# Slot loops written out with registers filled ahead, and the stretch between two slot stages in five parts

## The diff under test

It writes all 42 slots out on every engine, with no loop, and reads all 42 numbers of a stage into registers ahead of its first slot, in two halves of 21. GpSimd takes a slot's destinations straight from `early`, without the add into `dest`. Six of the eight late filter pieces are squared by VectorE after the four bias adds ahead of the first slots, and ScalarE takes their tanh ahead of its slots. The stretch between the two stages is cut into parts of 2, 2, 4, 4 and 4 tiles instead of four parts of 4. The add of `beta` goes behind the returns.

```diff
+    MIXED = [(0, 2), (2, 2), (4, 4), (8, 4), (12, 4)]
+    NM = len(MIXED)
+    EARLY_PIECES = 6
...
-        def run_slots(engine, step, depth, fetch=None):
-            held = [None]
-            def one(s, lo, hi, i, h):
-                step(s, lo, hi, i, h % RING, held[0] and held[0][h % UNROLL:])
-            def peeled(s):
-                if fetch is not None and s % UNROLL == 0:
-                    held[0] = fetch(s)
-                one(s, s, s, s // RING, s % UNROLL)
-            for s in range(LOOP_FROM):
-                peeled(s)
-            with engine.Fori(LOOP_FROM // UNROLL, LOOP_TO // UNROLL) as i:
-                if fetch is not None:
-                    held[0] = fetch(i * UNROLL)
-                for h in range(UNROLL):
-                    one(i * UNROLL + h, ...)
-            for s in range(LOOP_TO, MAIN + depth):
-                peeled(s)
+        def all_slots(table, kind, largest):
+            half = MAIN // 2
+            return window(table, kind, 0, 0, half, largest) + window(table, kind, half, 0, MAIN - half, largest)
+        def run_slots(step, depth, held=None):
+            for s in range(MAIN + depth):
+                step(s, s, s, s // RING, s % RING, held)
...
# SyncE, both layers
-                run_slots(sp, step, 0, lambda s: window(slot_row, ENG.SP, s, 0, UNROLL, E * RUN - P))
+                run_slots(step, 0, all_slots(slot_row, ENG.SP, E * RUN - P))
# GpSimd: return of a slot
-                def settle(s, lo, i, h):
-                    pool.wait_ge(early_ready[l], s + 1)
-                    if lo >= RING:
-                        pool.wait_ge(row_out[l][h], 16 * i)
-                    G.tensor_tensor(dest[:, h:h + 1], early[:, bass.ds(s, 1)], fill_rows[:, 0:1].bitcast(i32),
-                                    ALU.add).then_inc(dest_ready[l], 1)
...
-                            out=expert_out, out_offset=bass.IndirectOffsetOnAxis(ap=dest[:, h:h + 1], axis=0),
+                            out=expert_out, out_offset=bass.IndirectOffsetOnAxis(ap=early[:, s:s + 1], axis=0),
...
# GpSimd: beta
-            for g in range(NG):
-                xg = xres[:, g * GT:(g + 1) * GT, :]
-                steps.inc(G.tensor_tensor(xg, xg, beta[:, :].unsqueeze(1).to_broadcast([P, GT, D]), ALU.add))
-            steps.wait()
             return_rows(0)
+            for t0, n in MIXED:
+                xg = xres[:, t0:t0 + n, :]
+                steps.inc(G.tensor_tensor(xg, xg, beta[:, :].unsqueeze(1).to_broadcast([P, n, D]), ALU.add))
+            steps.wait()
...
# ScalarE, first mixture
-            first_up_weights(0)
-            run_slots(act, step0, DOWN, lambda s: window(slot_expert, ENG.Activation, s, -UP, UNROLL + UP, E - 1))
+            held = first_up_weights(0)
+            for k in range(EARLY_PIECES):
+                act.wait_ge(squared, k + 1)
+                nc.scalar.activation(late_piece(k), late_piece(k), ACT.Tanh).then_inc(filtered, 1)
+            run_slots(step0, DOWN, held)
...
             def first_up_weights(l):
-                first = window(slot_expert, ENG.Activation, 0, 0, UP, E - 1)
+                half = MAIN // 2
+                held = window(slot_expert, ENG.Activation, 0, 0, half, E - 1)
                 for s in range(UP):
-                    up_weights(l, 0, s, first[s])
+                    up_weights(l, 0, s, held[s])
+                return held + window(slot_expert, ENG.Activation, half, 0, MAIN - half, E - 1)
...
# VectorE, after each of the four bias adds
+                for k in ((0,), (1, 2), (3,), (4, 5))[g]:
+                    square_piece(late_piece(k))
...
# SyncE gathers, VectorE combines, GpSimd scales, ScalarE and TensorE turn and project by MIXED:
-            for g in range(NG):
-                combine(0, g, xagg)
-                layer_stats(xagg, g * GT, mix_stats)
+            for m, (t0, n) in enumerate(MIXED):
+                combine(0, m, t0, n, xagg)
+                layer_stats(xagg, t0, mix_stats, n)
...
# TensorE, first layer-1 products: part 1 is turned as soon as part 0 is projected
+                if m == 0:
+                    turn_mixed(1, MIXED[1][1], MIXED[1][0])
# TensorE
-                run_slots(pe, step, DOWN, lambda s: window(slot_expert, ENG.PE, s, -DOWN, UNROLL - DOWN, E - 1))
+                run_slots(step, DOWN, all_slots(slot_expert, ENG.PE, E - 1))
```

More of the change, by code:

```diff
@@ L160, in gnn_moe_gnn_moe_kernel @@
         early = sb("early", [P, SLOTS], i32)
-        dest = sb("dest", [P, RING], i32)
+        dest = sb("dest", [P, 1], i32)
         nat = region[:, 0:RING * N].rearrange("p (r n) -> p r n", r=RING)
@@ L243, in gnn_moe_gnn_moe_kernel @@
         stats_ready = pair("stats_ready")
-        rstd_ready = sem("rstd_ready")
         xs_scale = sem("xs_scale")
@@ L269, in gnn_moe_gnn_moe_kernel @@
         early_ready = pair("early_ready")
-        dest_ready = pair("dest_ready")
         up_done = pair("up_done")
@@ L276, in gnn_moe_gnn_moe_kernel @@
         row_out = [[sem(f"row_out{l}_{n}") for n in range(RING)] for l in range(2)]
-        tok_in = [[sem(f"tok_in{l}_{g}") for g in range(NG)] for l in range(2)]
+        tok_in = [[sem(f"tok_in{l}_{g}") for g in range((NM, NG)[l])] for l in range(2)]
         combined = pair("combined")
@@ L414, in step @@
                         sp.dma_start(slot_in[:, h, :],
-                                     dispatched[bass.ds(rows[0], P), :]).then_inc(row_in[l][h], 16)
+                                     dispatched[bass.ds(rows[s], P), :]).then_inc(row_in[l][h], 16)
                 sp.wait_ge(slots_known[l], 1)
@@ L445, in slots @@
                         sp.wait_ge(exact_used, NT + 1)
-                for g in range(NG):
-                    sp.dma_start(tok[l][:, g * GT:(g + 1) * GT, :, :].rearrange("p t k d -> p t (k d)"),
-                                 expert_out[g * K * GW:(g + 1) * K * GW, :].rearrange(
+                for g, (t0, n) in enumerate(MIXED if l == 0 else [(g * GT, GT) for g in range(NG)]):
+                    sp.dma_start(tok[l][:, t0:t0 + n, :, :].rearrange("p t k d -> p t (k d)"),
+                                 expert_out[t0 * K * P:(t0 + n) * K * P, :].rearrange(
                                      "(t p k) d -> p t (k d)", p=P, k=K)).then_inc(tok_in[l][g], 16)
             slots(0)
-            sp.wait_ge(combined[0], NG)
+            sp.wait_ge(combined[0], NM)
             sp.dma_start(w12_1[:, :, 0, :], L1_ffn_w1.rearrange("e d f -> d e f")).then_inc(all_up_w_in, 16)
@@ L558, in return_rows @@
                 more.append(is_beyond(pool))
-                settle(0, 0, 0, 0)
-                run_slots(pool, step, 0)
+                run_slots(step, 0)
                 with pool.If(more[-1] > 0):
@@ L570, in return_rows, with scale_and_shift @@
                     carry(0, x_finished[l])
-            def scale_and_shift(t0, signal):
-                r, v = rstd[:, t0:t0 + GT], shift[:, t0:t0 + GT]
-                steps.inc(G.tensor_scalar(v, mv[:, t0:t0 + GT, 1], EPS, None, ALU.add))
+            def scale_and_shift(t0, n, signal):
+                r, v = rstd[:, t0:t0 + n], shift[:, t0:t0 + n]
+                steps.inc(G.tensor_scalar(v, mv[:, t0:t0 + n, 1], EPS, None, ALU.add))
                 steps.wait()
-                steps.inc(G.tensor_tensor(r, v, neg_half[:], ALU.pow))
+                steps.inc(G.tensor_tensor(r, v, neg_half[:, 0:n], ALU.pow))
                 steps.wait()
-                steps.inc(G.tensor_tensor(v, mv[:, t0:t0 + GT, 0], r, ALU.mult))
+                steps.inc(G.tensor_tensor(v, mv[:, t0:t0 + n, 0], r, ALU.mult))
                 steps.wait()
@@ L602, in _ @@
             pool.wait_ge(xn_ready[0], NG)
-            for g in range(NG):
-                xg = xres[:, g * GT:(g + 1) * GT, :]
-                steps.inc(G.tensor_tensor(xg, xg, beta[:, :].unsqueeze(1).to_broadcast([P, GT, D]), ALU.add))
+            return_rows(0)
+            for t0, n in MIXED:
+                xg = xres[:, t0:t0 + n, :]
+                steps.inc(G.tensor_tensor(xg, xg, beta[:, :].unsqueeze(1).to_broadcast([P, n, D]), ALU.add))
             steps.wait()
[L607 to L612, removed]
+            for m, (t0, n) in enumerate(MIXED):
+                pool.wait_ge(mix_stats, m + 1)
+                r, v = rstd[:, t0:t0 + n], shift[:, t0:t0 + n]
+                steps.inc(G.tensor_scalar(v, mv[:, t0:t0 + n, 1], EPS, None, ALU.add))
                 steps.wait()
[L614 to L617, removed]
+                G.tensor_tensor(r, v, neg_half[:, 0:n], ALU.pow).then_inc(mix_scale, 1)
+                pool.wait_ge(mix_scale, m + 1)
+                pool.wait_ge(xn1_stats, m + 1)
+                scale_and_shift(t0, n, xn1_scale)
             send_tokens(1)
@@ L690, in filter_piece @@
             def filter_piece(k, a):
-                act.wait_ge(squared, k + 1)
+                act.wait_ge(squared, EARLY_PIECES + k + 1)
                 nc.scalar.activation(a, a, ACT.Tanh).then_inc(filtered, 1)
```

(94 more changed lines are left out.)

9 lines of the change are left out of this document (1 added, 8 removed).

## What the kernel has to compute

```python
x = x + _L0_gnn_ref(_layernorm(x, axis=-1), adj, L0_gnn_w)
x = x + _L0_ffn_ref(_layernorm(x, axis=-1)[None], ...)[0]
x = x + _L1_gnn_ref(_layernorm(x, axis=-1), adj, adj, ...)
x = x + _L1_ffn_ref(_layernorm(x, axis=-1)[None], ...)[0]

# _L0_ffn_ref
    topk_vals, topk_idx = jax.lax.top_k(x @ gate_w + gate_b, 2)
    topk_w = jax.nn.softmax(topk_vals, axis=-1)
    h = jax.nn.relu(jnp.einsum('bsh,ehf->bsef', x, w1) + b1)
    expert_out = jnp.einsum('bsef,efh->bseh', h, w2) + b2
    y = x + sum over the two chosen of topk_w * expert_out
    return (y - mean(y)) / jnp.sqrt(var(y) + EPS) * gamma + beta
# _L1_gnn_ref
    filt = jnp.tanh(adj * adj) * (adj > 0)      # top 350 of each row are kept
    h2 = jnp.tanh(h @ W_proj + b_proj)
    return jax.nn.relu(new_adj @ (h2 @ W_gcn) + b_gcn)
# _L1_ffn_ref: as the first mixture, with silu(x w1) * (x w2), then w3
```

## Where the time went without the edit

| | before |
|---|---|
| time, median of 3 | 475.17 us |
| profiled execution: span | 474.5 us |
| TensorE / VectorE / ScalarE / GpSimd busy | 69% / 60% / 40% / 43% |
| slots' returns by GpSimd (L532), 84 of them | 85.6 us busy, mean 1019 ns; first at 172.5, last at 455.6 |
| GpSimd's `dest` adds (L520), 84 | 21.1 us busy, mean 252 ns |
| filter squares, VectorE (L1007), 45 | 40.5 us busy |
| filter tanh, ScalarE (L693), 45 | 36.5 us busy |
| the 8 late pieces together | VectorE 10.14 us from 240.97, ScalarE 9.95 us from 242.35 |

### Its profile

How to read it: one execution, slowest core, us unless ns; L and a number is a source line. 1 busy time by engine, 2 the same in 40 slices (tenths; PEclk the granted TensorE clock), 3 DMA queues, 4 the chain that set the end, 5 groups by cost and what they waited for, 6 DMA issues and landing times. The chain is left out here.

```text
span 474.5 us, 7879 instructions
## 1 busy us (share of the span) xinstructions
PE 326.1 (69%) x1751; PEld 235.9 (50%) x1752; DVE 285.9 (60%) x1028; ACT 187.6 (40%) x397; POOL 203.7 (43%) x313
## 2 busy tenths in 40 slices
PE   3666999999654887776720499999840088888910
PEld 2544555565343676565620245444440088888910
DVE  1999785247778467767778880007778134444507
ACT  3779374154321056767762412212420123333400
POOL 2022020100777846777852430000577536766830
PEclk9989899999955578989975589999955579999965
DMA  8697440320114444555405046000173656766635
GB/s 290 262 370 272 167 178 0 111 68 1 46 51 118 102 126 134 155 145 143 121 17 176 0 161 194 0 1 0 38 223 107 168 154 214 228 223 221 202 94 188
DMA packets 50591, 64.91 MB, mean 137 GB/s; under 512 B 7332, under 2 KB 38481, under 8 KB 48512
## 3 DMA queue, kind: packets, MB, share of 16 engines
q1 hardware_dynamic: 33728, 39.57, 26.9%
q10 hardware_dynamic: 12096, 16.52, 10.6%
q0 software_dynamic: 4736, 8.47, 5.7%
HBM read 41.89 MB, written 12.94 MB: 116 GB/s over the span
## 5 line engine op out<-in xcount | busy, mean ns | idle before, releaser
L1187 PE MATMUL bank<-adjT,xagg 128*128 128x512 f32 x256 | 122.5, 607 | 2.3 <-DVE xagg L843 2.0
L505 POOL DMA_INDIRECT dispatched<-xmoe,pos x64 | 63.8, 997 | 101.9 <-DVE pos L932 83.6
L532 POOL DMA_INDIRECT expert_out<-slot_out,dest x84 | 85.6, 1019 | 19.2 <-issue 9.9
L1187 PEld LDWEIGHTS bank<-adjT,xagg 128*128 128x128 f32 x256 | 45.5, 194 | 39.7 <-issue 39.3
L1200 PE MATMUL bank<-ident,region 128*128 128x128 f32 x256 | 39.9, 303 | 20.3 <-DVE adjT L860 9.9
L1200 PEld LDWEIGHTS bank<-ident,region 128*128 128x128 f32 x256 | 34.1, 157 | 38.0 <-issue 28.2
L1321 PE MATMUL bank<-slotT,adjT 128*128 128x128 f32 x336 | 46.1, 282 | 0.0
L1310 PE MATMUL bank<-region,hbuf 128*128 x168 | 30.8, 309 | 18.5 <-ACT hbuf L726 14.6
L1321 PEld LDWEIGHTS bank<-slotT,adjT 128*128 128x128 f32 x336 | 42.6, 199 | 0.0
L1329 PE MATMUL bank<-ident,slot_in 128*128 128x128 f32 x84 | 24.4, 293 | 25.8 <-DMA slot_in<-dispatched 22.8
L1159 DVE TENSOR_TENSOR hbuf<-adjT,bank 128x256 f32<-128x256 f32 x42 | 17.7, 421 | 38.9 <-ACT adjT L783 36.9
(11 more groups left out here) (167 smaller groups left out, 484.8 us busy)
## 6 DMA issues: line engine op xcount, KB each, us to landing
region<-in_adj_dram SPq DMA_DIRECT2D x16, 1024.0 KB, 6.4
adjT<-region ACTq DMA_DIRECT2D x42, 256.0 KB
slot_in<-dispatched SPq DMA_DIRECT2D x84, 65.0 KB
region<-in_L_ffn_w_dram ACTq DMA_DIRECT2D x42, 128.0 KB, 2.1
region<-in_L_ffn_w_dram SPq DMA_DIRECT2D x2, 2048.0 KB, 11.1
dispatched<-fill_rows SPq DMA_DIRECT2D x32, 65.0 KB, 3.5
region<-expert_out SPq DMA_DIRECT2D x4, 512.0 KB, 5.6
adjT<-expert_out SPq DMA_DIRECT2D x4, 512.0 KB, 5.6
```

The costliest lines, as they stand in the source:

```text
L505: G.indirect_dma_start(out=dispatched, out_offset=bass.IndirectOffsetOnAxis(ap=pos[:, k, t:t + 1], axis=0), in_=xmoe[:, t, :], in_offset=N ...
L532: G.indirect_dma_start(out=expert_out, out_offset=bass.IndirectOffsetOnAxis(ap=dest[:, h:h + 1], axis=0), in_=slot_out[:, h, :], in_offset ...
L1187: return [lambda j=j: T.matmul(bank[g][:], xagg[:, j, :], adjT[:, j, g * GW:(g + 1) * GW], start=(j == first), stop=(j == last)) for j in ...
```

## A guess before measuring

It took ScalarE's "issue" holes in both slot stages and the stretch between as limits: 475.2 - 6 (first stage: -16 + 10) - 3 (second) - 4 (stretch) = about 462 us; predicted 461 us, range 450 to 472 us.

## Timing with the edit

Run time went down by 4.6%.

The changed kernel takes 455.82 us (median of 4 runs, 451.79 to 459.95) where the kernel before, timed beside it, takes 476.24 us. The ratio is 0.9542, with a 95% interval of 0.9491 to 0.9592: 4.6% faster. One of the four runs, at 459.95 us, was in a slower state of the chip and is left out of the ratio; the other three are 451.79 to 456.49 us. The profiled execution spans 453.3 us, against 474.5 us.

The account below looks back on a forecast made before the run.

Parts of the forecast that it names:

- The holes at each loop pass: Both slot stages: ScalarE idles for "issue" at each pass end; written out, four holes per layer go, about 10 us each layer.
- GpSimd's add and backlog: First slot stage: GpSimd loses a 0.2 us add per slot and trails the last copies; shorter backlog gives another 6 us.
- The fill ahead of the slots: Before first-layer slots: 42 loads at 0.2 us and six tanh pieces of 1.24 us put the first relu 10 us later.
- The second layer, -9 + 6 us: Second slot stage: 9 us gained, 6 us lost as SyncE fills 42 registers only after the scatter; net -3 us.
- The stretch between the layers: Gather to first transposes: half-size first parts halve combine, statistics and ScalarE's part and shorten the gather; -4 us.
- the late pieces and beta hide behind the gather: Between the stages: late pieces were already hidden behind the gather, and beta behind the returns hides there too; no term.
- The feared case of 0.35 us per load: Ahead of slots: 34 more loads delay each layer 12 us, plus 7.4 us of pieces; about 482 us; slower chance 0.10.
- Its 482 us: Whole-kernel time if loads cost 0.35 us each, setting those losses against 24 us gained in all.

## Afterwards

### Why the prediction was right in the whole, and where its sum missed

The main cause of the gain is that ScalarE's register reads no longer stand between the slots, together with the removal of GpSimd's add in the first layer. The old kernel read ten expert numbers on ScalarE in the middle of every eight slots of the first layer, which took 2.79 us each time, and eight in the second, 2.26 us. With these reads out, and the add, the time from first to last return fell from 72.2 to 55.8 us and from 68.1 to 60.3 us.

**The holes at each loop pass, 10 us in each layer.** The forecast took them from ScalarE's "issue" waits (12.9 and 10.3 us) and put them down to the end of the pass with its reads. The size was about right; of the two causes it is the reads. With the loop kept and only ScalarE's reads moved to a table entry that is a multiple of four, sixteen registers took 1.16 us, the first layer's slots fell from 72.2 to 64.6 us and the whole from 473.44 to 458.76 us. With the slots written out and the add gone but the same reads left in, ScalarE kept its five holes, the first layer took 73.0 us and the whole 469.01 us. In the second layer that kernel took 65.7 us against 68.4 us; the add put back alone cost nothing there (60.4 against 60.3 us), so up to 2.7 us of that layer may be the loop's. The forecast counted four holes by passes and argued that the straight-line slots at the start have none; there are five, one per read, and the first stands ahead of any branch of ScalarE's. The Trainium skill ("Runtime: NRT & Kernel Launch", section "Instruction fetch mechanics") says that a taken branch whose target is outside a small window stalls until the code is fetched; the traces show branches of 0.04 to 0.25 us and no such stall, and by that rule the written-out kernel with the old reads would have been the fast one. For register loads such as the runtime adds to a program the same section gives about 200 ns per register. The kernel's own reads, whose tables lie in SBUF, come near it when they are slow (4.3 to 6.0 us for 21 registers, 0.20 to 0.29 us each), and not when they are fast (0.07 us each).

**GpSimd's add and backlog, 6 us in the first layer.** It was mis-sized: with the add put back alone, the first layer takes 66.2 instead of 55.8 us, 10.4 us more, and the kernel 469.35 us. GpSimd's 1.61 us a slot then is the pace and VectorE waits for returned buffers, 11.4 us in all. Single adds last up to 0.86 us there, while VectorE squares, and never over 0.24 us in the second layer. The two causes hide each other: taking away the add and the loop with the reads left in gave nothing (73.0 us), taking away the reads and the loop with the add left in gave 6.0 us, all together gave 16.4 us. The forecast's sum of 10 + 6 = 16 us for this layer matches, but in part by luck: it added two terms that do not add, with too much on the holes and too little on the add.

**The fill ahead of the slots, 10 us later in the first layer.** This is the step that failed. It added ScalarE's loads (42 at 0.2 us) and six tanh pieces in a row. Measured is a first relu 4.9 us later. ScalarE did work its row off in that order, but every term was smaller: its copies ended at 159.8 instead of 161.1 us, its reads took 6.1 instead of 8.4 us and its pieces ran from 167.9 to 174.3 us, 6.4 instead of 7.4 us. And its row was not the path that counts. TensorE reads the same 42 numbers itself, in 1.6 + 5.0 us from 165.4 us on, which held its first transposes back until 172.1 us; the forecast had no term for that. From the start of these reads to the first relu it is 8.9 us in the changed kernel, and also in the kernels with the add put back and with four equal parts, where ScalarE was done with its pieces 2.9 and 2.7 us before that relu. In the old kernel it was 2.9 us, with a read of 0.6 us. So 6.0 us more of reads on TensorE, which began 1.2 us earlier, make the 4.9 us. The bias adds did not come later either: VectorE's last one ended at 163.8 us against 165.0 us before.

**The second layer, -9 + 6 us.** Measured -7.8 + 4.9 us. SyncE waits for the scatter and only then reads, 6.5 us for 42 registers where it was 0.8 us for eight.

**The stretch between the layers, -4 us.** Measured -6.9 us, all of it from the smaller first parts and the early turning of the second of them: with four equal parts the kernel takes 462.65 us and the stretch 96.5 us again. The forecast counted the path up to the first transposes; the projection behind them is halved too, so the first product comes 9.2 us earlier after the last return, and 2.3 us of that are lost again by the last product. That the late pieces and beta hide behind the gather was right: moving them changed nothing in that stretch.

In sum -11.3 - 2.9 - 6.9 = -21.1 us against the -13 us that the terms of the forecast make: 5 us come from the fill, 3 us from the stretch. The feared case of 0.35 us per load did not come; the reads cost 0.14 to 0.18 us per register over the two halves of a fill. Its 482 us also rest on a slip: it set 24 us of gains against the losses, while the forecast's own gains are 16 + 9 + 4 = 29 us, which makes 478 us.

### What to carry to other kernels

Look at the register reads of each engine in the trace, not only at its busy rows: a wait for "issue" in a loop can be a single read of 2.8 us. Before a loop is written out, move the read's start, here to a multiple of four entries: that alone, with the loop kept, brought 14.7 us, and the same shift in the filled-ahead kernel took about 3 us off the wait ahead of the slots in each layer. And when a hole is closed, look up which engine was catching up in it: GpSimd's 0.2 us add was free while ScalarE stopped every eight slots, and cost 10 us when it no longer did.

### What the runs showed of the hardware that was not expected

- A register read's time depends on where in the table it starts. From a multiple of four entries: 8 registers 0.53 to 0.60 us (medians of the first layer; single reads of the second took up to 1.02 us), 16 registers 1.16 us, 21 registers 1.4 to 1.6 us, 20 and 22 registers 1.2 to 1.9 us in the first layer and 1.3 to 2.7 us in the second. From other entries: 8 registers 2.26 us, 10 registers 2.79 us, 21 registers 4.3 to 5.0 us in the first layer and 5.0 to 6.0 us in the second. The cheap starts include entries that are no multiple of eight (28, and s + 4 with s a multiple of eight), and the costly starts include even entries (s + 6, s + 10), so among these tables neither two nor eight is the step, but four. Where in memory the table itself begins was not varied, so whether the entry or its address counts is open.
- GpSimd's add of 128 x 1 numbers takes 0.2 us in the second layer, beside a VectorE that is partly idle, and up to 0.86 us beside one that squares 640 columns at a time. The Trainium skill ("SBUF — State Buffer", section "SBUF: two separate sides") says that a VectorE operation with two inputs in SBUF and a GpSimd operation that reads SBUF exclude each other for the whole instruction. The longest adds agree; no run here isolates it.
- In the changed kernel three engines are nearly full beside the first layer's slots, VectorE most: from 200 to 220 us it is busy 19.62 of 20 us, TensorE 19.17 and ScalarE 18.92 (columns: stretch, length, then busy us of PE, PEld, DVE, ACT and POOL with instructions, PEclk, DMA share, GB/s):

```profile
200.00:220.00 20.00, 19.17 (x137) 15.61 (x137) 19.62 (x62) 18.92 (x46) 15.26 (x16) 1.00 0.69 190
```
